# Unread products on zeros ahead of four waits of the second attention's TensorE program

**Profile.** One profiled execution on the slowest core, in us unless ns is written; L12 is line 12 of the kernel. 1 busy time (PEld: TensorE's weight loads), 2 busy tenths in 40 slices (PEclk: granted clock), 3 DMA queues, 4 the chain that ended last, 5 costly groups with the idle time before them and its releaser, 6 DMA issues. The chain is left out here.

```text
span 531.2 us, 14225 instructions
## 1 busy us (share of the span) xinstructions
PE 476.4 (90%) x4433; PEld 383.2 (72%) x4433; DVE 363.0 (68%) x1268; ACT 295.8 (56%) x839; POOL 282.8 (53%) x368
## 2 busy tenths in 40 slices
PE   5679999999999989999988998999998898899990
PEld 3556666665556789999977776777776487799990
DVE  3685768777885675666788888996796766633432
ACT  2125464554564546777788854855753445566660
POOL 3624454536838477865741442341754727775461
PEclk9998999898995689999989998989898869999996
DMA  7999500000000213234159944000000011333424
GB/s 229 307 332 326 201 1 2 1 1 17 28 6 32 56 59 84 82 87 142 42 211 322 304 193 160 1 2 2 26 17 22 23 47 48 93 88 92 141 81 135
DMA packets 28394, 53.74 MB, mean 101 GB/s; under 512 B 4833, under 2 KB 24225, under 8 KB 27265
## 3 DMA queue, kind: packets, MB, share of 16 engines
q1 hardware_dynamic: 23232, 42.17, 24.9%
q0 software_dynamic: 4544, 9.45, 5.3%
q10 hardware_dynamic: 544, 1.20, 0.7%
HBM read 42.32 MB, written 29.81 MB: 136 GB/s over the span
## 5 line engine op out<-in xcount | busy, mean ns | idle before, releaser
L1784 ACT ACTIVATE probs<-ps,w1s 128x128 f32<-128x128 f32 x312 | 89.4, 371 | 49.1 <-PE ps L2247 49.1
L851 POOL DMA_INDIRECT ybuf<-yt,xg x78 | 77.5, 994 | 41.3 <-DVE yt L1209 30.4
L2247 PE MATMUL ps<-xgT,w1s 128*128 128x128 f32 x624 | 84.4, 279 | 6.5 <-ACT xgT L1770 4.4
L2247 PEld LDWEIGHTS ps<-xgT,w1s 128*128 128x128 f32 x624 | 76.9, 194 | 9.0 <-ACT xgT L1770 5.1
L2257 PE MATMUL ps<-w,probs 128*128 x624 | 83.4, 278 | 0.0
L954 DVE TENSOR_REDUCE negm<-ps 128x2 f32<-128x512 f32 (+1 forms) x96 | 60.4, 686 | 28.7 <-PE ps L2116 20.5
L2257 PEld LDWEIGHTS ps<-w,probs 128*128 128x128 f32 x624 | 76.5, 194 | 0.2
L797 POOL DMA_INDIRECT xbuf<-rsc,sloti x64 | 64.3, 1005 | 21.7 <-issue 15.5
L875 POOL TENSOR_SCALAR_AFFINE_SELECT probs<-probs 128x512 f32<-128x512 f32 x64 | 40.0, 648 | 60.4 <-ACT probs L1950 60.4
L1733 ACT ACTIVATE probs<-ps 128x512 f32<-128x512 f32 x96 | 51.2, 603 | 35.7 <-PE ps L2139 35.2
L742 POOL TENSOR_SCALAR_AFFINE_SELECT probs<-probs 128x512 f32<-128x512 f32 x64 | 39.6, 643 | 46.8 <-ACT probs L1733 46.4
(11 more groups left out here) (297 smaller groups left out, 1062.5 us busy)
## 6 DMA issues: line engine op xcount, KB each, us to landing
xbuf<-in_c_pads SPq DMA_DIRECT2D x16, 1122.0 KB, 17.8
xg<-xbuf SPq DMA_DIRECT2D x78, 66.0 KB, 1.9
w<-in_w SPq DMA_DIRECT2D x2, 2064.0 KB, 23.3
w<-in_w SPq DMA_DIRECT2D x2, 2048.0 KB, 35.0
ybuf<-yt,xg POOLq DMA_INDIRECT x78, 2.2
probs<-in_c_sel ACTq DMA_DIRECT2D x2, 512.0 KB, 5.5
bias<-in_b SPq DMA_DIRECT2D x2, 512.0 KB, 30.4
xbuf<-rsc,sloti POOLq DMA_INDIRECT x64, 2.4
```

What stands on the lines that cost most here:

```text
L851: pool.indirect_dma_start(out=ybuf[l][:, :], out_offset=bass.IndirectOffsetOnAxis(ap=xg[n % AHEAD][:, D:D + 1].bitcast(I32), axis=0), in_= ...
L1784: ins = act.activation(hidT[n % 3][:, c * P:(c + 1) * P], ps[:, LOOP_BANKS[l]["h"][n % 2], c * P:(c + 1) * P], ACT.Gelu if l == 0 else ACT ...
L2247: mm = pe.matmul(ps[:, LOOP_BANKS[l]["h"][n % 2], c * P:(c + 1) * P], w[:, c * P:(c + 1) * P], xgT[n % 2][:], start=True, stop=True)
```

**Timings so far.**

| | us |
|---|---|
| median of the runs shown | 535.57 |
| the three runs | 535.57, 553.46, 529.27 |
| the profiled execution | 532.95 |
| its span, first to last instruction | 531.2 |
| granted share of TensorE's clock over the span | 0.925 |

**Computes.**

```python
q, k, v = proj(Wq), proj(Wk), proj(Wv)            # of the normed x; heads of 8, segments of 32
pq, pk = elu(q) + 1, elu(k) + 1
S_chunk = einsum('bnchk,bnchv->bnhkv', pkc, vc)   # a state per segment
S_excl = cumsum(S_chunk) - S_chunk
inter = einsum('bnchk,bnhkv->bnchv', pqc, S_excl)
intra = (einsum('bnchk,bndhk->bnhcd', pqc, pkc) * tri) @ vc
denom = sum(pqc * (z_excl + cumsum(pkc))) + EPS
x_out = x + ((inter + intra) / denom) @ Wo.T
u = x @ Wu.T
attn_w = softmax(concat(u against means of earlier segments, u against the running mean))
h = einsum('btn,bthk,bnhkv->bthv', gates_cached, pq, S_cum)
out = gate_current * x_out + h
```

**Modification.**

`unread_products` gets the bank that it writes as an argument, with bank 7 as before where none is given. Four places call it:

- `turn_keys`: the bank is taken first, then come 4 products for batch 0 and 2 for each other batch, then the wait for elu.
- `spread1`: the first bank is taken first, then come 2 products, then the waits for `hi` and `lo`.
- `turn_back1`: the bank is taken first, then comes 1 product, then the wait for the division.
- Step (-2, 2): 4 products into the first hidden bank of the first expert part (bank 5), ahead of the wait for the last y copies. This stands ahead of the first projection.

In all 4 + 18 + 16 + 8 = 46 products. The real products that follow start their banks anew, so the results are the same.

```diff
-            def unread_products(n):
+            def unread_products(n, bank=ps[:, BO, :]):
 
                 for _ in range(n):
-                    pe.matmul(ps[:, BO, :], zerob[:], aboveb[:].unsqueeze(1).broadcast_to((P, 4, P)), start=True, stop=True)
+                    pe.matmul(bank, zerob[:], aboveb[:].unsqueeze(1).broadcast_to((P, 4, P)), start=True, stop=True)
...
             def turn_keys(b):
+                bank = take1("pkT", b)
+                unread_products(4 if b == 0 else 2, bank)
                 wait(pe, "elu", b, 1)
-                bank = take1("pkT", b)
                 for t in range(2):
...
             def spread1(b):
 
-                wait(pe, "rounded", b, 1)
-                wait(pe, "rest", b, 1)
                 for n in range(4):
                     bank = take1("sel", b, n)
+                    if n == 0:
+                        unread_products(2, bank)
+                        wait(pe, "rounded", b, 1)
+                        wait(pe, "rest", b, 1)
...
             def turn_back1(b):
 
+                bank = take1("onT", b)
+                unread_products(1, bank)
                 wait(pe, "divided", b, 1)
-                bank = take1("onT", b)
...
                     if (c, s) == (-2, 2):
+                        unread_products(4, ps[:, LOOP_BANKS[0]["h"][0], :])
                         pe.wait_ge(ms[0]["y_copied"], ET + 1)
```

**Effect.** The edit saved 0.98% of the run time.

The changed kernel's median is 525.94 us (20 runs, 522.42 to 541.71) against 532.25 us for the kernel before beside it (20 runs, 526.85 to 553.46): ratio 0.9902, 95% interval 0.9877 to 0.9928. That is faster, and within 2%. In a second comparison the same program gave 530.47 us (12 runs) against 530.76 (23 runs), ratio 0.9986 (0.9937 to 1.0034). So the gain lies between nothing and some 1%, 0 to 6 us. Ratios leave disturbed executions out, so one can differ from the quotient of its two medians.

The account below looks back on a forecast made before the run. TensorE, nearly always late, and its half-clock stretches were taken to bound the second attention. Cost 4.4 less 0.4, 1.35, 1.5 and 1.5 gave -0.35 us: from 532.95 to 532.6 us, range 526 to 540.

Parts of the forecast that it names:

- the first rival: Second attention: the fills hold the clock through most of the stage; 526.0 us, chance 0.20.
- What bounds the stage: Second attention, 267 to 436 us: TensorE nearly always late, with seven stretches at half clock, together 34.1 us.
- The fills in batches 0 and 1, the weighings and the projections: Products there fall into TensorE's idle: cost 0 in batches 0 and 1; weighings' idle down 0.44 us, projections' 0.22.
- the rival by which the gaps move along: Loops through scores and chunk states: idle shifts, products outside the first two batches are paid; 540.3 us, chance 0.15.
- The first stretch: Batch 0's spread and transposes: fills cut idle from 1.70 to about 0.4 us, clock holds; 1.35 us gained, bounds 0 to 1.5.
- The cost of 4.4 us: TensorE time of the 46 products not covered by idle, summed by place; bounds nearly nothing to 8.7 us.
- Spread's products: Ahead of spread: paid 1.2 us in all in batches 2, 4, 5 and 6, 0.6 in batch 7; 0 in batch 3.
- The 1.7 us for the key transposes of batches 5 and 7: Products there run at half clock with no gap behind them, 0.87 us each.
- The other six stretches: Later slow stretches: one near 377.88 and half of that at 396 regained, 1.5 us each; others left; bounds 0 to 8.5.
- The rival by which the clock doesn't answer: Second attention: zeros don't count as work or gaps are too short to matter, costs are paid; 537.4 us, chance 0.20.

Follow-up runs that it names:

- gaps_again: Against the kernel before: 32 unread products, only in idle gaps of the trace (start, spread of batch 1, chunk states, gates, rows, one transposes back); 529.04 us, ratio 0.9876.
- steady_only: The changed kernel without the 10 products of the start, leaving the 36 of the steady batches; 530.37 us, ratio 1.0031 to the kernel before.
- rows32: The changed kernel with all 46 products in place, each with 32 of the 128 rows; 535.52 us, ratio 1.0107 to the kernel before.
- gaps_no_chunk: The kernel with 32 products in gaps alone, without the 7 ahead of the chunk states of batches 1 and 3; 522.70 us, ratio 0.9832 to the kernel before.
- in_gaps: The changed kernel with spread's products of batches 1 to 7 moved ahead of idle weighings and more added in gaps, 65 in all; 521.95 us, ratio 0.9892.

**Why the prediction was right, and where it was off.**

The forecast was 532.6 us and no change that can be told; measured are 525.94 us (ratio 0.9902) and, the second time, 530.47 (0.9986). Within 2% holds, and the median of the first comparison lies at the low edge of the range, 526, just under it. By sizes the first rival, with its 526.0, came nearer in that comparison, and the forecast in the other. But the stage, where the whole edit acts, was 4.83 us shorter where the sum had 0.35, and as short in the profile of the second comparison. That the second median lies so near to 532.6 is therefore luck and not the sum's doing, and the width of the range took in the rest. Step by step:

- *What bounds the stage.* Right. It is TensorE, and its clock: with the clock held (gaps_again) the stage takes 153.88 us, 12.2 less than before with all its real work done, and 34.1 us at half clock times 0.39 are 13.3.
- *The fills in batches 0 and 1, the weighings and the projections.* Right, place by place. Idle before the weighings of batches 2 and 6 fell by 0.40 and 0.38 where 0.44 was said, before the projections by 0.22. What fell into this idle cost nothing, and the rival by which the gaps move along falls.
- *The first stretch.* Right: full clock from 270 to 328, spread and two transposes in 2.37 us (about 2.4 said), 1.5 us won. That it was the fills that held it is not shown: steady_only, without the ten products of the start, held it in its profile too.
- *The cost of 4.4 us.* Right in kind, too high in size. Spread's products are paid, as said. In the batches that ran at full clock before and after, or beside gaps_again where before had a fall, the products cost 0.52 us (batch 2 to 3), 0.33 (5 to 6) and 0.74 (6 to 7); the last two come from these lines of gaps_again, which has two products of its own in the last, against the 18.51 and 19.73 shown of after:

```profile
310.44:327.36 16.92, 16.21 (x194) 12.78 (x190) 14.45 (x53) 11.59 (x30) 6.62 (x10) 1.00 0.61 214
...
365.86:384.04 18.18, 16.54 (x200) 12.97 (x196) 14.49 (x63) 12.20 (x31) 7.64 (x11) 1.00 0.03 8
384.04:403.03 18.99, 18.59 (x225) 14.69 (x222) 15.75 (x63) 11.60 (x29) 12.05 (x19) 1.00 0.08 24
```

  Some 0.5 a batch over the six batches 2 to 7 makes about 3 us. By the stage it is less: 13.6 us less at half clock times 0.39 are 5.3, and the stage fell by 4.83, which leaves 0.5; rows32, where the time at half clock is that of before, gave 2.9. So the cost was 0.5 to 3 us; the accounts are not reconciled. The 1.7 us for the key transposes of batches 5 and 7, priced at half clock, is one term that was too large: batch 7's stood at full clock after. In the stage the sum was 4.5 us off. With a cost of 0.5 us, 3.5 of that is this term (4.4 less 0.4 said) and 1.0 the clock; with 3 us it is 1.0 and 3.5.
- *The other six stretches.* This step was mis-sized too. It said that 379 and half of 396 would hold, 3.0 us in all, and left 328, 355, 413 and 423 as they were. Measured in the stage: 379 and all of 396 held, 3.4 us of the last two went, and 328 grew by 3.4, so 3.4 us less at half clock than said, at 0.39 some 1.3 us. Its reason for leaving those, that no fill stands in the gap ahead of them, looks too narrow, though each case rests on one profile: the first half of 396 held with its idle still there (0.44 us for 0.45), and gaps_no_chunk held at 328 with 1.20 us of idle.
- *The rival by which the clock doesn't answer.* Refuted by the runs as a whole: with products in gaps, time at half clock in the stage goes from 34.1 us to none in four profiles. The Trainium skill ("TensorE: Matmul & The Clock Gate", section "Why this matters for your kernels") asks only that there be no idle gaps longer than any in this stage. The runs disagree that this is enough: the longest idle here is 1.64 us, the clock fell seven times all the same, and products in some of the gaps took the falls away.

Left open: why the two comparisons differ by more than their intervals, whether a product of 32 rows counts for less with the clock (the kernel's own scores and chunk states are such products), and which single fill a stage needs; the falls in the first attention vary from one execution to the next by more than a single fill can be worth.

**What to carry to other kernels.**

Where TensorE bounds a stage, is busy nine tenths of it and still runs stretches at half clock, price a microsecond of those from pairs of equal work (here 0.4 us), and look for idle like that filled here (0.4 to 1.6 us) to fill with products of 128 rows that nobody reads, after the bank is taken and ahead of the wait. Put them only where the trace shows idle behind them: 32 so placed did better than 46 placed by a rule, and 82 by that rule gained nothing. Judge such an edit by the granted clock of many executions, since one profile shows only one choice of the places where it falls.

**What was not expected of the hardware.**

- Products of 32 rows take TensorE as long as those of 128 (384 ns and 379) and at the places of the change hold the clock far less: 73.2 us at half clock in the mean for 59.4. In the gaps alone the difference, 59.0 for 55.4 over six executions each, is too small to tell.
- Zeros do hold the clock: in_gaps, with 65 such products, ran the stage at a granted clock of 1.00, for 0.90 before.
- A gap of 1.2 us is followed by a fall in one kernel (after, 327.89) and not in another (gaps_no_chunk, 327.60). So the length of one gap doesn't decide.
